# Expert stage: rows between the two products padded from 704 to 768 columns, and one gather place moved

## The diff under test

The two buffers of gated rows grow from 704 to 768 columns. VectorE zeroes columns 704 to 767 of both once, and TensorE waits for that once. The sixth transposition, the sixth copy and the sixth product of each tile now have 128 rows instead of 64, and ScalarE copies chunks 3 to 5 in one instruction instead of two. The room in `work` comes from the second gather place, which is left out; the places move up by one, and the fourth is now the first 256 columns from the exponential table on in the constants (`table`). Gather 3 therefore waits until `gates_done` is marked, and the key rotation uses `table` as scratch instead of `zrow`.

```diff
--- before.py
+++ after.py
@@ -264,7 +264,7 @@
         k_mm, v_mm, k_saved, v_saved, k_roped, rope_step, sin_signed, stack_ones = map(
             sem, ("k_mm", "v_mm", "k_saved", "v_saved", "k_roped", "rope_step", "sin_signed", "stack_ones"))
         q_raw, pq_step, stacked_late, vst_zero = map(sem, ("q_raw", "pq_step", "stacked_late", "vst_zero"))
-        y_saved, skip_ready = sem("y_saved"), sem("skip_ready")
+        y_saved, skip_ready, pad_zero = sem("y_saved"), sem("skip_ready"), sem("pad_zero")
         gelu_read, f2_last = sem("gelu_read"), sem("f2_last")
         sp_exped, sp_squared = sem("sp_exped"), sem("sp_squared")
         bout_added, bias_step, bias_split, f_rounded, fy_done, f2_rounded = map(
@@ -292,10 +292,11 @@
         xnt = c(2 * T).rearrange("p (k t) -> p k t", k=2)
 
         c = Carve(work, xnt_at)
-        xg = [c(2 * H, F16) for _ in range(2)] + [rope_s[:].bitcast(F16), zrow[:].bitcast(F16)]
+        table = cons[:, CON["lut"][0]:CON["lut"][0] + H]
+        xg = [c(2 * H, F16)] + [a.bitcast(F16) for a in (rope_s[:], zrow[:], table)]
         xgt = [c(4 * P, F16) for _ in range(2)]
         silu_h = [c(I) for _ in range(2)]
-        hbuf = [c(I) for _ in range(2)]
+        hbuf = [c(KI * P) for _ in range(2)]
         xh = Carve(work, c.at)(NT * 2 * H, F16).rearrange("p (t two h) -> p t two h", t=NT, two=2)
         xg += [Carve(work, c.at + n * H)(2 * H, F16) for n in range(8)]
         fw_raw = c(2 * F)
@@ -306,7 +307,7 @@
         in_tile = c(2 * NT * SLOT_TILES, F16).rearrange("p (s i) -> p s i", s=2 * NT)
         in_row = c(2 * NT * P, F16).rearrange("p (s r) -> p s r", s=2 * NT)
         lane = c(1)
-        assert c.at <= xnt_at + 2 * H + 4 * P + 4 * I
+        assert c.at <= xnt_at + H + 4 * P + 2 * I + 2 * KI * P
         c = Carve(dtp)
         fw_scr = [c(64) for _ in range(4)]
         c = Carve(work)
@@ -505,6 +506,8 @@
             def gather_rows(i):
                 if i >= HELD:
                     pool.wait_ge(row_mm, held_until(i))
+                if place_of(i) == 3:
+                    pool.wait_ge(gates_done, 1)
                 pool.indirect_dma_start(
                     xg[place_of(i)], None, rows16,
                     bass.IndirectOffsetOnAxis(ap=token_of[:, i:i + 1].bitcast(U32), axis=0)) \
@@ -534,7 +537,7 @@
             for t in range(NT):
                 k = xn[:, t, :].rearrange("p (h r) -> p h r", r=HD)
                 a = mixp[:, 0:H].rearrange("p (h r) -> p h r", r=HD)
-                b = zrow[:].rearrange("p (h r) -> p h r", r=HD)
+                b = table.rearrange("p (h r) -> p h r", r=HD)
                 cs = ang[:, 64 + t * 8:72 + t * 8].unsqueeze(1).broadcast_to([P, NHEAD, HD])
                 sn = sin8[:, t * 8:t * 8 + 8].unsqueeze(1).broadcast_to([P, NHEAD, HD])
                 rope_link(nc.gpsimd.tensor_tensor(a, k, cs, ALU.mult))
@@ -785,6 +788,7 @@
             pe.wait_ge(k_saved, NT // 2)
             pe.wait_ge(tokens_known, 1)
             pe.wait_ge(experts_known, 1)
+            pe.wait_ge(pad_zero, 2)
 
             def expert_of(i):
                 return pe.value_load(tile_expert[0:1, bass.ds(i, 1)], min_val=0, max_val=E - 1)
@@ -818,9 +822,8 @@
                 pe.wait_ge(h_done, i + 1)
                 need(pe, ht_copied, 2 * i)
                 for j in range(KI):
-                    w = min(P, I - j * P)
-                    last = nc.tensor.transpose(ps[0:w, 4 + j // 3, (j % 3) * P:(j % 3 + 1) * P],
-                                               hbuf[b][:, j * P:j * P + w], ident)
+                    last = nc.tensor.transpose(ps[:, 4 + j // 3, (j % 3) * P:(j % 3 + 1) * P],
+                                               hbuf[b][:, j * P:(j + 1) * P], ident)
                     if j % 3 == 2:
                         last.then_inc(ht_mm, 1)
 
@@ -831,9 +834,8 @@
                 pe.wait_ge(ht_copied, 2 * i + 2)
                 need(pe, down_copied, i)
                 for j in range(KI):
-                    w = min(P, I - j * P)
-                    last = mm(ps[:, 7, 0:H], ht[b][0:w, j, :],
-                              w2s[0:w, bass.ds(e, 1), j, :].rearrange("p a n -> p (a n)"),
+                    last = mm(ps[:, 7, 0:H], ht[b][:, j, :],
+                              w2s[:, bass.ds(e, 1), j, :].rearrange("p a n -> p (a n)"),
                               start=(j == 0), stop=(j == KI - 1))
                 last.then_inc(down_mm, 1)
 
@@ -1245,8 +1247,7 @@
                 need(act, down_mm, i - 1)
                 A(ht[b][:, 0:3, :], ps[:, 4, 0:3 * P], ACT.Copy).then_inc(ht_copied, 1)
                 act.wait_ge(ht_mm, 2 * i + 2)
-                A(ht[b][:, 3:5, :], ps[:, 5, 0:2 * P], ACT.Copy)
-                A(ht[b][0:I - 5 * P, 5, :], ps[0:I - 5 * P, 5, 2 * P:3 * P], ACT.Copy).then_inc(ht_copied, 1)
+                A(ht[b][:, 3:6, :], ps[:, 5, 0:3 * P], ACT.Copy).then_inc(ht_copied, 1)
 
             skewed(act, SLOT_TILES, [(2, copy_ht), (0, copy_rows), (1, silus)])
             if upto < 3:
@@ -1661,6 +1662,8 @@
             dve.wait_ge(token_mm, 1)
             v.tensor_copy(token_of[:], ps[:, 7, 0:SLOT_TILES]).then_inc(tokens_known, 1)
 
+            for b in range(2):
+                v.memset(hbuf[b][:, I:KI * P], 0.0).then_inc(pad_zero, 1)
             tx = texp.rearrange("p (i e) -> p i e", e=E)
             link(v.tensor_tensor(tx, col(CON, cons, "tile_index").unsqueeze(2).broadcast_to([P, SLOT_TILES + 1, E]),
                                  upto_.unsqueeze(1).broadcast_to([P, SLOT_TILES + 1, E]), ALU.is_ge))
@@ -1688,7 +1691,7 @@
                 dve.wait_ge(up_mm, 2 * i + 2)
                 dve.wait_ge(silu_done, i + 1)
                 need(dve, ht_mm, 2 * i - 2)
-                v.tensor_tensor(hbuf[b].rearrange("p (h n) -> p h n", h=2),
+                v.tensor_tensor(hbuf[b][:, 0:I].rearrange("p (h n) -> p h n", h=2),
                                 silu_h[b].rearrange("p (h n) -> p h n", h=2), ps[:, 2:4, 0:IC], ALU.mult) \
                     .then_inc(h_done, 1)
```

## The program it belongs to

```python
B, S, H, I, E = (4, 256, 256, 704, 8)
xf = layernorm(x).reshape(-1, H)
routing_weights = softmax_integer(xf @ w_gate.T)     # exponentials by a table of 129 entries
top_w, top_i = jax.lax.top_k(routing_weights, 2)
top_w = top_w / top_w.sum(axis=-1, keepdims=True)
combine = jnp.zeros((T, E)).at[jnp.arange(T)[:, None], top_i].add(top_w)
for e in range(E):
    h = silu(xf @ w1[e].T) * (xf @ w3[e].T)           # T x 704
    out = out + combine[:, e:e + 1] * (h @ w2[e].T)   # T x 256
```

## Baseline

| what | value |
|---|---|
| median of 3 runs | 621.23 us (620.27 to 621.61) |
| the profiled execution: time, span | 623.97 us, 622.1 us |
| mean granted TensorE clock | 0.897 of full speed |
| TensorE matmuls busy | 484.7 us, 78% of the span |
| VectorE, ScalarE, GpSimd busy | 408.6, 342.1, 281.1 us |
| share of the chain that ended last: L811, L835, L822 | 13%, 10%, 3% |
| `gates_done` marked (L1685) | 209.83 us after the span's start |

### One profiled run, no edit

The page is one execution under the profiler, slowest core; times in us unless marked ns, Lnnn a source line. Parts: engine busy times, 40 slices in busy tenths (PEclk is TensorE's granted clock), DMA queues, the critical chain, the costliest instruction groups (busy, mean ns, idle before and its releaser), DMA issues.

```text
span 622.1 us, 9637 instructions
## 1 busy us (share of the span) xinstructions
PE 484.7 (78%) x3168; PEld 274.6 (44%) x3176; DVE 408.6 (66%) x586; ACT 342.1 (55%) x519; POOL 281.1 (45%) x274
## 2 busy tenths in 40 slices
PE   3534887787866799999999999077888888985465
PEld 1111333332353477666776666063333333752234
DVE  2879999999985511111533333665888885499995
ACT  2494888688845222222233225835899997216362
POOL 0003788788503999996444000749521111700042
PEclk9555999999987899999999999559899999997586
DMA  8900000000098311003113103310000000000001
GB/s 311 386 0 1 0 2 0 0 2 0 0 347 343 123 43 43 18 18 111 35 35 102 35 18 111 111 32 0 3 3 1 0 0 3 1 1 0 1 25 43
DMA packets 12229, 35.87 MB, mean 58 GB/s; under 512 B 1720, under 2 KB 8000, under 8 KB 10656
## 3 DMA queue, kind: packets, MB, share of 16 engines
q1 hardware_dynamic: 10320, 30.25, 13.0%
q0 software_dynamic: 1872, 5.11, 2.9%
HBM read 30.24 MB, written 5.11 MB: 57 GB/s over the span
## 4 chain that ended last, share of the span: by engine, by line
PE 45%; DVE 15%; ACT 6%; issue 4%; DMA 3%; POOL 2%; ACTq 0%; DVEq 0%; POOLq 0%
PE ps L811 13%; PE ps L835 10%; PE ps L923 4%; ACT work L1319 4%; PE ps L822 3%; PE ps L913 3%; DVE weights L1762 2%; POOL weights L554 1%; PE ps L908 1%; DMA weights<-expert_rows,slots 1%; DVE stats L1404 1%; PE ps L1100 1%; PE ps L1006 1%; PE ps L874 1%; DVE weights L1566 1%
## 5 line engine op out<-in xcount | busy, mean ns | idle before, releaser
L481 POOL TENSOR_TENSOR weights<-weights,work 128x1024 f32<-128x1024 f32 x31 | 73.2, 2362 | 73.5 <-DVE weights L1501 72.4
L811 PE MATMUL ps<-weights,work 128*128 x552 | 90.8, 320 | 0.0
L1762 DVE TENSOR_REDUCE weights<-ps 128x1024 f32 (+1 forms) x64 | 78.0, 1226 | 16.6 <-PE ps L908 16.4
L1691 DVE TENSOR_TENSOR work<-work,ps 128x704 f32<-128x704 f32 x23 | 20.4, 887 | 93.4 <-PE ps L811 93.4
L695 PE MATMUL ps<-weights,constants 128*128 128x512 f32 x128 | 62.7, 613 | 17.3 <-POOL weights L481 17.3
L1501 DVE TENSOR_TENSOR_SCAN weights<-weights,ps 128x1024 f32<-128x1024 f32 x32 | 73.2, 2286 | 2.8 <-ACT weights L1160 0.2
L1319 ACT ACTIVATE work<-ps 128x512 f32<-128x512 f32 x128 | 70.1, 600 | 8.8 <-PE ps L913 8.2
L835 PE MATMUL ps<-weights,work 128*128 (+1 forms) x276 | 67.8, 387 | 0.8 <-ACT work L1249 0.8
L811 PEld LDWEIGHTS ps<-weights,work 128*128 128x128 f16 x552 | 52.5, 97 | 31.9 <-issue 0.9
L1246 ACT ACTIVATE work<-ps 128x384 f32<-128x384 f32 x23 | 11.3, 491 | 99.9 <-PE ps L822 99.9
L835 PEld LDWEIGHTS ps<-weights,work 128*128 128x128 f32 (+1 forms) x276 | 49.5, 188 | 14.8 <-issue 8.7
(11 more groups left out here) (263 smaller groups left out, 973.1 us busy)
## 6 DMA issues: line engine op xcount, KB each, us to landing
weights<-in_w SPq DMA_DIRECT2D x8, 1408.0 KB, 13.9
weights<-in_w SPq DMA_DIRECT2D x8, 768.0 KB, 9.4
expert_rows<-work SPq DMA_DIRECT2D x23, 128.0 KB, 1.7
work<-in_ffn_w SPq DMA_DIRECT2D x2, 1024.0 KB, 5.4
weights<-in_late SPq DMA_DIRECT2D x1, 1536.0 KB, 7.0
resid<-in_x SPq DMA_DIRECT2D x1, 1024.0 KB, 8.0
weights<-in_bc_select SPq DMA_DIRECT2D x1, 1024.0 KB, 10.1
normed_rows<-work SPq DMA_DIRECT2D x2, 512.0 KB, 7.7
```

The lines of the kernel that those rows point to most:

```text
L481: nc.gpsimd.tensor_tensor(state[k % 4], state[k % 4], crow[k % 2], ALU.mult).then_inc(prod_done, 1)
L811: last = mm(ps[:, 2 * m + h, 0:IC], xgt[b][:, (2 * px + k) * P:(2 * px + k + 1) * P], w13h[:, bass.ds(e, 1), m, k, h * IC:(h + 1) * IC, pw ...
L1762: v.tensor_reduce(rows[:, 2 * half:2 * half + 2, :, 24], ps[:, 2 * half:2 * half + 2, :].rearrange("p j (t k) -> p j t k", t=2), AX.X, ALU ...
```

## Forecast, written ahead of the run

TensorE was taken to bound the expert stage, in rounds of about 7.53 us. Terms of -1.0 (up to round 13), +1.6 (clock), -12 x 0.5 (later tiles) and +0.3 (sundries) gave -5.1 us: 616.1 us, range 611.5 to 620.0.

## Timing with the edit

The kernel now needs 1.2% less time.

The changed kernel takes 613.84 us (median of 4 runs, 610.07 to 617.57) where the kernel before takes 621.42 us (620.27 to 623.51) beside it. The ratio is 0.9875, with a 95% interval of 0.9838 to 0.9912, so it is 7.6 us faster. The profiled executions are at opposite ends of their spreads: 610.07 us with a span of 608.2 us after, 623.97 us with 622.1 us before.

A forecast was written before the change was run, and what follows sets the result against it.

The forecast's parts named there:

- 0.5 us less per tile, 11 to 12 us over 23 tiles: Down product: twelve full loads take 2.5 us instead of 3.03 us, so 0.5 us less per tile, 11 to 12 us over 23.
- it stalls over 5 us: Tile 13: rows land at 295.0 us, TensorE is ready at about 289.4, so it stalls over 5 us.
- 8.5 to 9 us late: GpSimd, after gather 3 waits for the gate weights: 8.5 to 9 us late rather than 11.
- 2 to 2.5 us: Start of the expert stage: gate weights 2 to 2.5 us earlier, as waiting GpSimd leaves VectorE alone.
- the sharing: VectorE's instruction on 8 elements takes 1.32 us, a sign that VectorE is held up by GpSimd.
- 1.6 us lost: After tile 13's stall: TensorE's clock is probably low, slowing six turns and the round's up product, 1.6 us lost.
- the first gate product 1.2 us earlier: Start of the expert stage: with earlier gate weights, the first gate product comes 1.2 us earlier.
- The sum: Whole kernel: -1.0 (up to round 13) + 1.6 (clock) - 12 x 0.5 (tiles after) + 0.3 (sundries) = -5.1 us, 616.1 us.

## Looking back

### Why the prediction held, and where its terms were wrong

**The main cause.** The kernel is 7.6 us faster because the last of the six chunks of each down product (the product with w2) no longer has 64 rows. Between neighbours of 128 rows, TensorE's weight load of 64 rows started only after an idle gap of 0.33 us, and so did the next full load, instead of running ahead beside the matmuls. With all loads at 128 rows both gaps are gone and a round of the expert stage is 7.19 us instead of 7.53 us; in the profiled executions the stage, of 23 tiles, took 173.3 us instead of 181.6 us. With only the down product put back at 64 rows in the changed kernel, and all else left changed, the time was 620.58 us (ratio to the kernel before 1.0004, 0.9967 to 1.0041) and the round 7.53 us; with that product at 96 rows it was 612.01 us (ratio 0.9877, 0.9811 to 0.9944) and 7.19 us. With the padding kept and gather 3 sent to a free tile, where it waits for nothing, it was 614.84 us (ratio 0.9874, 0.9815 to 0.9933): the moved gather place has no part in the gain that the times show. In each round before, the second load of the short pair had no wait: the gap stood at the change from 128 to 64 rows and at the one back. The Trainium skill, page "TensorEngine Tiling (Array Packing)", section "Key Properties", says that changing the tiling mode drains TensorE. Its section "Available Configurations" lists 64 rows by 128 columns as a mode of its own. The traces agree with that, at 0.33 us for each change, and 96 rows behaved as the full height does. The same list has 128 rows by 64 columns as a mode too, and there the traces show no gap: the loads of 64 columns in the transpositions before the change had 0.0 us of idle time before them. Whether any of these loads really ran in another mode no run here shows; that the height of 64 rows brings the gaps is shown.

**Step "0.5 us less per tile, 11 to 12 us over 23 tiles": right mechanism, wrong size.** It was taken from load to load: 3.03 us from the first load of the down product to the first of the next transpositions, which indeed became 2.52 us. But with the gaps gone the loads run ahead of their matmuls again. Behind the second gap, the first transposition's load and matmul began together at 317.88 us; now the load begins 0.22 us before its matmul (319.82 and 320.04 us), and the six transposition loads are spread over 0.79 instead of 0.61 us. From matmul to matmul the down product shrank from 2.88 to 2.59 us and the transpositions from 0.71 to 0.65 us. A round lost 0.34 us, where 0.5 us were forecast; over 23 tiles that would be 7.8 us, and not 11 to 12 us.

**Step "it stalls over 5 us" at tile 13: it did not happen.** The forecast let GpSimd come 8.5 to 9 us late, since gather 3 waits for the gate weights, counted 3.7 us from the issue of tile 13's gather to the landing of its rows, and so put the landing of tile 13 at 295.0 us and TensorE's readiness at about 289.4 us. GpSimd was only 5.9 us late (288.34 against 282.48 us). First, the gate weights came 3.6 us earlier (206.25 against 209.83 us), not 2 to 2.5 us. Second, GpSimd itself had been slowed before by VectorE's table work: its first two rounds of split and gather took 5.5 and 5.4 us, and now 4.6 and 4.7 us, so that 7.4 us of lateness at gather 3 were 5.9 us at gather 5. The forecast had seen the sharing on one side only. Third, the rows landed 2.8 us after issue, at 291.1 us, and TensorE, gaining less per tile than forecast, wanted them at 291.6 us. That round took 7.44 us instead of 7.19 us, with 0.24 us of idle time that no wait explains; with 96 rows, also with a late gather, the same round took 7.19 us. So the margin was about half a microsecond, and the place is nearly free here by a narrow gap, not by a wide one.

**Step "1.6 us lost" to a low clock after that stall:** there was no stall at tile 13, so there was no such loss. But a low clock at the start of the stage did cost about that much, 1.4 us before and 1.6 us after, next to the kernel with the down product alone back at 64 rows, whose clock was at full speed there; the last section has the rows.

**Step "the first gate product 1.2 us earlier":** it was 0.8 us earlier on the clock of the trace and 1.0 us counted from the landing. VectorE was ready earlier, but then waited 2.77 us for ScalarE's silu. With the gather place moved alone the kernel took 621.26 us (ratio 0.9991, 0.9962 to 1.002), so the earlier gate weights are no part of the gain that the times can show.

**The sum** came out at 616.1 us because a gain taken 3.7 us too large (0.16 us x 23) and losses of about 7 us that did not come (stall and clock) made up for part of each other. The direction follows from the right cause, the gaps at the chunk of 64 rows; that the sum came within 2.3 us of the measured 613.84 us is in good part luck.

### What to carry to other kernels

When the contraction length leaves a last chunk of 64 rows between full ones, look at the weight loads in the timeline: an idle gap before the first short load and another before the next full one is a price that is paid for every tile, and padding the chunk with zeros removes it at no cost in matmul time (before the change the trace has a mean of 379 ns for the matmuls of 128 rows and of 429 ns for those of 64). Here it was worth 0.34 us of a round of 7.53 us. It was seen with float32 operands, and with 64, 96 and 128 rows only; a product over 96 rows was enough. Read such a gain from matmul start to matmul start, since loads that get free to run ahead will take back part of what is seen between loads. When a helper engine's start is delayed, work out the lateness again after the first few pieces, with both engines undisturbed, before a stall far downstream is forecast from it.

### What the hardware showed beyond that

- **A half-width load has no such gap.** Before the change the sixth transposition had 64 columns instead of 64 rows. The groups by form from 213 to 377 us of the kernel before show the loads of 64 columns behind no idle time, and the short rows behind 0.33 us each:

```profile
L835 PEld LDWEIGHTS ps<-weights,work 64*128 64x128 f32 x42 | 6.2, 184 | 7.0 <-issue 7.0
...
L822 PEld LDWEIGHTS ps<-constants,work 128*64 128x64 f32 x21 | 2.3, 111 | 0.0
```

- **VectorE and GpSimd held each other up, whole instructions long.** Before the change, the VectorE instruction on 8 elements per row that finishes the gate weights took 1.32 us beside GpSimd's subtraction (207.16 to 208.68 us) and ended at 208.70 us, just behind it. In the four kernels whose gather 3 waits for the gate weights it took 0.17 us; with the padding alone, where GpSimd works on beside it, 1.32 us again. The Trainium skill, page "SBUF — State Buffer", section "SBUF: two separate sides", describes the port pair that the two share as locked for the whole instruction; the ends of the two instructions agree with that.
- **The low clock at the start of the stage moved about, and cost about the same each time.** Before, the first six transpositions ran slowly (1.09 us of loads, granted clock 0.70 from 210 to 212 us), and the up product behind them (the one with w1 and w3) took 4.49 us until the next down product, with the clock at 0.50 (1.2 GHz) from 212 to 214 us. After, the six transpositions ran at speed (0.64 us), but that up product took 5.34 us, again at 0.50 from 212 to 214 us; in later rounds it takes 3.73 us. From the first of these transpositions to the first down product that makes 6.25 us before and 6.48 us after. With only the down product put back at 64 rows it was 4.84 us, as the clock was at full speed from 208 us on; but there it had been at 0.50 from 201 to 206 us, and the first up product of the stage was slower by about as much (5.95 us until the next transpositions, against 4.49 us in the changed kernel). TensorE had been idle for 2.3 to 3.5 us right before these transpositions in all three; what the low clock has to do with that stays open.
